# First expert slot routed by its own short chain, token statistics stored beside the rows, next expert's loads held

### Which function is being tuned?

```python
x = x + mix(layernorm(x))
x = x + cross_attention(ctx, layernorm(x))
h = layernorm(x)                                  # 800 tokens x 512
route = sigmoid(h @ Wr + br)                      # 800 x 8
expert = argmax(route, axis=1)
for e in range(8):
    y += (expert == e)[:, None] * (gelu(h @ W1[e]) @ W2[e])   # 512 -> 2048 -> 512
return x + y * max(route, axis=1)
```

### What does the change do?

- The table in HBM gets three more columns for each token (mean, inverse deviation, gate), rows of 515 numbers instead of 512. The columns are stored by two small transfers, one for tiles 0 to 5 and one for tile 6. The gathered rows hold them, and the matmul chain that made `sm` is gone; the gate's maximum and sigmoid are taken in two parts (`G`) ahead of the end of the logits.
- The first slot's token list is made by a chain of its own: the rank among expert 0's tokens (`rank0`), a one-hot of it, seven matmuls with two columns, `idx0`. The general list comes after the first rows are normalised. The slots' bounds `ctl` are copied before, and not after, the general list.
- The loads of expert 1's weights wait for the first normalised rows; the loads and splits of expert 0's pieces 3 to 6 come one place sooner, and the load of piece 7 stands behind the stores of the statistics.
- The last tile's output product (`Y 6`) is cut after five heads, with the logits of tile 4 and the transposes of tile 5 between; the numbers of `keep_running` matmuls change; copies of the first slot's rows move from VectorE to ScalarE.

Sizes, semaphores, the zero row and buffers are left out of the diff.

```diff
-NREC = 2 + E
+NREC = 3 + E
+DX = D + 3
...
-    d_tok = dram("scr_tokens", (NTOK + 1, D))
+    d_tok = dram("scr_tokens", (NTOK + 1, DX))
...
-            ("Y", 3), ("A", 3), ("B", 3), ("H", 0), ("Y", 4), ("A", 4), ("B", 4), ("T", 3), ("H", 1),
-            ("Y", 5), ("A", 5), ("L", 3), ("B", 5), ("T", 4), ("H", 2), ("Y", 6), ("A", 6), ("B", 6), ("L", 4),
-            ("T", 5), ("T", 6), ("L", 5), ("L", 6)]
+            ("H", 0), ("H", 1), ("Y", 3), ("A", 3), ("B", 3), ("H", 2), ("Y", 4), ("A", 4), ("B", 4), ("T", 3), ("H", 3),
+            ("Y", 5), ("A", 5), ("L", 3), ("B", 5), ("T", 4), ("Y", 6), ("L", 4), ("T", 5), ("y", 6), ("A", 6), ("B", 6),
+            ("L", 5), ("T", 6), ("G", 0), ("L", 6), ("G", 1)]
+    gate_tiles = [slice(0, NT - 1), slice(NT - 1, NT)]
...
-                if b >= 4:
-                    load_weights(0, 0, range(b, b + 1))
+                if b < NT - 1:
+                    load_weights(0, 0, range(b + 1, b + 2))
+            whole = (NT - 1) * P
+            sp.wait_ge(s_gate, 1)
+            sp.dma_start(d_tok[0:whole, D:D + 3].rearrange("(t p) v -> p t v", p=P), rec[:, 1:NT, 0:3],
+                         allow_slow_non_contiguous=True).then_inc(s_x2out[1], 16)
+            sp.wait_ge(s_gate, 2)
+            sp.dma_start(d_tok[whole:NTOK, D:D + 3], rec[0:TLAST, NT, 0:3]).then_inc(s_x2out[1], 16)
             sp.wait_ge(s_yd, NT)
             sp.dma_start(first_last[:], w_src(*pieces[NW - 1][:1], 0, pieces[NW - 1][1])).then_inc(s_w[(NW - 1) % 4], 16)
+            sp.wait_ge(s_x3g, 1)
...
-                pool.wait_ge(s_x2out[k], 16 * ((NT + 1 - k) // 2))
+                pool.wait_ge(s_x2out[k], 16 * ((NT + 1 - k) // 2 + 2 * k))
...
-            gather(idx[:, 0:1])
+            gather(idx0[:])
+            pool.wait_ge(s_idx, 2)
...
+                        heads = range(HEADS)
+                        if b == NT - 1:
+                            heads = heads[5:] if what == "y" else heads[:5]
+                        for h in heads:
                             pe.wait_ge(s_otl, ot_done(half * HEADS + h))
                             last = split_products(pe, zbank[b % 2][0:r, :],
                                                   [((ot_h[:, h, cols], ot_l[:, h, cols]), (wo_h[:, h, :], wo_l[:, h, :]))],
                                                   h == 0, h == HEADS - 1)
-                        last.then_inc(s_yd, 1)
+                        if HEADS - 1 in heads:
+                            last.then_inc(s_yd, 1)
...
-            keep_running(bank[3], wsh[0][:, 0, :], 18)
+            keep_running(bank[3], wsh[0][:, 0, :], 5)
             for b in range(NT):
                 if b % HALF == 0:
                     pe.wait_ge(s_ohi, b // HALF + 1)
                 r = tile_rows(b)
-                last = pe.matmul(bank[2][:, 0:NSLOT], ohp[0:r, b, :], ohi[0:r, b, :], start=b == 0, stop=b == NT - 1)
+                last = pe.matmul(bank[5][:, 0:2], ohp[0:r, b, :], tokr[0:r, b, :], start=b == 0, stop=b == NT - 1)
             last.then_inc(s_tp, 1)
-            keep_running(bank[3], wsh[0][:, 0, :], 3)
-            pe.wait_ge(s_ohv, 1)
-            for b in range(NT):
-                r = tile_rows(b)
-                last = pe.matmul(bank[5][:, 0:3 * NSLOT], ohp[0:r, b, :].bitcast(F32), ohv[0:r, b, :, :].rearrange("p v s -> p (v s)"),
-                                 start=b == 0, stop=b == NT - 1)
-            last.then_inc(s_tp, 1)
-            keep_running(bank[3], wsh[0][:, 0, :], 16)
+
+            keep_running(bank[3], wsh[0][:, 0, :], 20)
...
-            keep_running(bank[3], wsh[0][:, 0, :], 5)
+            for b in range(NT):
+                if b % HALF == 0:
+                    pe.wait_ge(s_ohi, b // HALF + 3)
+                r = tile_rows(b)
+                last = pe.matmul(bank[6][:, 0:NSLOT], ohp[0:r, b, :], ohi[0:r, b, :], start=b == 0, stop=b == NT - 1)
+            last.then_inc(s_tp, 1)
+            keep_running(bank[3], wsh[0][:, 0, :], 2)
...
+                    elif what == "G":
+                        act.wait_ge(s_lm, k + 1)
+                        act.activation(rec[:, gate_tiles[k].start + 1:gate_tiles[k].stop + 1, 2], lmx[:, gate_tiles[k]],
+                                       ACT.Sigmoid).then_inc(s_gate, 1)
...
-            high_weights(0, 3)
-            act.wait_ge(s_lm, 1)
-            act.activation(vals[:, :, 2], lmx[:], ACT.Sigmoid).then_inc(s_gate, 1)
             act.wait_ge(s_yd, NT)
-            for q in range(4, NW):
+            high_weights(0, 4)
+            for q in range(5, NW):
                 high_weights(0, q)
+            act.wait_ge(s_gat, 16)
+            act.copy(pg[:], gat[:, D + 2:D + 3])
+            act.copy(x2g[:], gat[:, 0:D]).then_inc(s_gfree, 1)
             tokens(0)
...
+                    elif what == "G":
+                        ch.add(dve.reduce_max(lmx[:, gate_tiles[k]], rec[:, gate_tiles[k].start + 1:gate_tiles[k].stop + 1,
+                                                                         3:NREC], AX))
+                        tally(s_lm)
...
+            def norm_tokens(n):
+                dve.wait_ge(s_gat, n * 16 + 16)
+                ch.add(dve.tensor_scalar(x3g[:], gat[:, 0:D], gat[:, D:D + 1], gat[:, D + 1:D + 2], ALU.subtract, ALU.mult))
+                tally(s_x3g)
+
+            def keep_tokens(n):
+                ch.add(dve.tensor_copy(x2g[:], gat[:, 0:D]))
+                ch.add(dve.tensor_copy(pg[:], gat[:, D + 2:D + 3]))
+                tally(s_gfree)
...
+            ch.add(dve.tensor_tensor(rank0[:], bank[0][:, 0:NT * E].rearrange("p (b e) -> p b e", e=E)[:, :, 0], upto[:, 0, 0:NT],
+                                     ALU.add))
+            ch.join()
+            ch.add(dve.scalar_tensor_tensor(rank0[:], rank0[:], 1.0, oh[:, 0:NT, 0].bitcast(F32), ALU.add, ALU.mult))
+            ch.join()
+            for part in range(2):
+                bs = slice(part * HALF, min((part + 1) * HALF, NT))
+                n = [P, bs.stop - bs.start, P]
+                ch.add(dve.tensor_tensor(ohp[:, bs, :], iota[:, 1:P + 1].unsqueeze(1).broadcast_to(n),
+                                         rank0[:, bs].unsqueeze(2).broadcast_to(n), ALU.is_equal))
+                tally(s_ohi)
...
+            dve.wait_ge(s_tp, 1)
+            ch.add(dve.tensor_scalar(idx0[:], bank[5][:, 0:1], float(NTOK), None, ALU.add))
+            tally(s_idx)
+            low_weights(0, 4)
...
+            ch.add(dve.tensor_copy(ctl[:], slot_of[:]))
+            tally(s_ctl)
...
+            norm_tokens(0)
...
             positions(1)
             tally(s_ohi)
-            dve.wait_ge(s_gate, 1)
-            ch.add(dve.tensor_tensor(ohv[t], ohs[t].unsqueeze(2).broadcast_to([P, NT, 3, NSLOT]),
-                                     vals[t].unsqueeze(3).broadcast_to([P, NT, 3, NSLOT]), ALU.mult))
-            tally(s_ohv)
-            dve.wait_ge(s_tp, 1)
-            ch.add(dve.tensor_scalar(idx[:], bank[2][:, 0:NSLOT], float(NTOK), None, ALU.add))
+            split_tokens(0)
+            dve.wait_ge(s_tp, 2)
+            ch.add(dve.tensor_scalar(idx[:], bank[6][:, 0:NSLOT], float(NTOK), None, ALU.add))
             tally(s_idx)
-            ch.add(dve.tensor_copy(ctl[:], slot_of[:]))
-            tally(s_ctl)
-            low_weights(0, 3)
-            dve.wait_ge(s_tp, 2)
-            ch.add(dve.tensor_copy(sm[:].rearrange("p s v -> p v s"),
-                                   bank[5][:, 0:3 * NSLOT].rearrange("p (v s) -> p v s", v=3)))
-            ch.join()
-
-
             dve.sem_inc(s_yo, 1)
...
-            low_weights(0, 4)
-            norm_tokens(0)
-            keep_tokens(0)
-            split_tokens(0)
             low_weights(0, 5)
             low_weights(0, 6)
             low_weights(0, 7)
-            slots(dve, slot, ch, 4)
+            dve.wait_ge(s_gfree, 1)
+            slots(dve, slot, ch, 3)
```

More of the change, by code:

```diff
@@ L234, in build @@
     tokv = mem("tokv", [P, NT])
-    iota = mem("iota", [P, P])
+    iota = mem("iota", [P, P + 1])
     before = mem("before", [P, P])
@@ L375, in build @@
     mem.at = raw_at
-    gat = mem("gat", [P, D])
+    gat = mem("gat", [P, DX])
     x3g = mem("x3g", [P, D])
@@ L382, in build @@
     mem.at = tables_at
-    cur = mem("cur", [P, 3])
     pg = mem("pg", [P, 1])
     idx = mem("idx", [P, NSLOT], I32)
-    sm = mem("sm", [P, NSLOT, 3])
+    idx0 = mem("idx0", [P, 1], I32)
+    tokr = mem("tokr", [P, NT, 2], F32R)
+    rank0 = mem("rank0", [P, NT])
     idc = mem("idc", [P, 2], I32)
@@ L404, in build @@
     slot_of = mem("slot_of", [P, 2, E])
-    vals = mem("vals", [P, NT, 3])
     ohs = mem("ohs", [P, NT, NSLOT])
@@ L408, in build @@
     assert mem.at <= mem.where(zf)
-    mem.at = end_b
-    ohv = mem("ohv", [P, NT, 3, NSLOT])
     s_x = [sem(f"s_xin{b}") for b in range(B)]
@@ L449, in build @@
         "s_mvx", "s_rsx", "s_csp", "s_cs", "s_xtb", "s_x2t", "s_lp", "s_lr"))
-    s_lm, s_gate, s_oh, s_rk, s_ohi, s_ohv, s_tp, s_idx, s_ctl = (sem(n) for n in (
```

(63 more changed lines are left out.)

### What does the profiler show before the change?

One profiled execution on the slowest core, in us unless ns is written; L12 is line 12 of the kernel. 1 busy time (PEld: TensorE's weight loads), 2 busy tenths in 40 slices (PEclk: granted clock), 3 DMA queues, 4 the chain that ended last, 5 costly groups with the idle time before them and its releaser, 6 DMA issues.

```text
span 1047.8 us, 18264 instructions
## 1 busy us (share of the span) xinstructions
PE 1026.5 (98%) x6115; PEld 938.2 (90%) x6116; DVE 811.1 (77%) x1401; ACT 560.6 (53%) x1108; POOL 112.4 (11%) x95
## 2 busy tenths in 40 slices
PE   8999999999999999999999999999999999999997
PEld 7979998999999999999999999998977887788886
DVE  7888666888979889798897987675668956847992
ACT  3525565545545455454554445672455846837871
POOL 2622200000000000000000000000111210211221
PEclk9999999999999999999999999999999999999999
DMA  8433984344323433234332343488258955946970
GB/s 274 125 119 129 313 293 168 84 166 125 107 94 94 169 124 108 93 95 169 123 109 93 95 139 131 149 286 310 91 174 284 353 214 183 344 165 227 359 265 22
DMA packets 108533, 182.45 MB, mean 174 GB/s; under 512 B 31742, under 2 KB 50686, under 8 KB 106576
## 3 DMA queue, kind: packets, MB, share of 16 engines
q1 hardware_dynamic: 106816, 177.45, 50.2%
q0 software_dynamic: 1680, 4.53, 1.2%
HBM read 145.84 MB, written 37.10 MB: 175 GB/s over the span
## 4 chain that ended last, share of the span: by engine, by line
PE 77%; DVE 8%; DMA 5%; issue 4%; ACT 3%; SPq 1%; DVEq 0%; ACTq 0%; POOL 0%; POOLq 0%
PE bank L636 22%; PE bank L638 22%; PE bank L637 22%; PE bank L1156 4%; DMA stage<-in_W 2%; PE bank L1297 1%; PE bank L1143 1%; PE bank L1174 1%; DMA w<-in_WoT 1%; PE bank L1141 1%; PE bank L1173 1%; DVE wsl L1616 1%; ACT wsh L1472 1%; SPq L675 1%; DVE hs L1685 1%
## 5 line engine op out<-in xcount | busy, mean ns | idle before, releaser
L636 PE MATMUL bank<-pt_h,xn_h 128*128 128x256 f32 (+1 forms) x576 | 167.2, 290 | 0.0
L638 PE MATMUL bank<-pt_h,xn_l 128*128 128x256 f32 (+1 forms) x576 | 164.8, 286 | 0.0
L637 PE MATMUL bank<-pt_l,xn_h 128*128 128x256 f32 (+1 forms) x576 | 164.7, 286 | 0.0
L1616 DVE TENSOR_TENSOR wsl<-stage,wsh 128x2048 fp32r<-128x2048 f32 x63 | 143.3, 2289 | 22.2 <-ACT wsh L1472 20.0
L636 PE MATMUL bank<-xt_h,qt_h 128*128 128x410 f32 (+1 forms) x384 | 136.4, 355 | 0.8 <-ACT pr L1427 0.8
L637 PE MATMUL bank<-xt_l,qt_h 128*128 128x410 f32 (+1 forms) x384 | 134.1, 349 | 0.0
L638 PE MATMUL bank<-xt_h,qt_l 128*128 128x410 f32 (+1 forms) x384 | 134.1, 349 | 0.0
L1472 ACT CAST wsh<-stage 128x2048 fp32r<-128x2048 f32 x63 | 120.6, 1917 | 17.3 <-PE bank L638 11.2
L636 PEld LDWEIGHTS bank<-pt_h,xn_h 128*128 128x128 f32 x576 | 109.0, 189 | 0.8
L637 PEld LDWEIGHTS bank<-pt_l,xn_h 128*128 128x128 f32 x576 | 109.1, 189 | 0.0
L638 PEld LDWEIGHTS bank<-pt_h,xn_l 128*128 128x128 f32 x576 | 109.0, 189 | 0.0
(11 more groups left out here) (262 smaller groups left out, 2425.3 us busy)
## 6 DMA issues: line engine op xcount, KB each, us to landing
stage<-in_W SPq DMA_DIRECT2D x63, 1024.0 KB, 6.9
scr_q<-st SPq DMA_DIRECT2D x16, 800.0 KB, 4.3
qf<-scr_q SPq DMA_DIRECT2D x8, 1600.0 KB, 6.6
zr<-scr_z SPq DMA_DIRECT2D x16, 800.0 KB, 5.6
scr_z<-zf SPq DMA_DIRECT2D x7, 1600.0 KB, 5.2
rt<-in_ctxT SPq DMA_DIRECT2D x7, 1444.0 KB, 12.9
raw<-in_ctx SPq DMA_DIRECT2D x8, 768.0 KB, 4.5
mrow<-scr_rows SPq DMA_DIRECT2D x14, 361.0 KB, 3.9
```

What stands on the lines that cost most here:

```text
L636: pe.matmul(dest, lh, rh, start=start and k == 0, stop=False)
L637: pe.matmul(dest, lh, rl, start=False, stop=False)
L638: last = pe.matmul(dest, ll, rh, start=False, stop=stop and k == n - 1)
L1616: return dve.tensor_tensor(dst, src, high.bitcast(F32), ALU.subtract)
```

### What were the times without the change?

| what | before |
| --- | --- |
| time, median of 3 runs | 1048.16 us |
| the profiled execution's own time | 1049.56 us |
| its span in the profile | 1047.8 us |
| PE busy | 1026.5 us (98%) |
| DVE busy | 811.1 us (77%) |
| ACT busy | 560.6 us (53%) |
| DMA, mean | 174 GB/s |
| chain that ended last | PE 77%, DVE 8%, DMA 5%, issue 4%, ACT 3% |
| last logits written to first matmul of the first slot | 774.2 to 792.7 us |

### Faster or slower?

The kernel needs nearly the same time, 0.25% less.

The changed kernel takes 1046.03 us, the median of 14 runs; the kernel before takes 1048.85 us in the 14 runs beside it. The ratio is 0.9975 with a 95% interval of 0.9964 to 0.9987, so 2.6 us are gained, somewhere between 1.4 and 3.8.

What follows compares the result with a forecast made beforehand. Between last logits and first slot, one chain from the counts' scan to the first matmul was taken to bound the time. The sum, 2.5 to 3.5 us with about 0.3 from the tail, gave 3.3 less: 1044.9 us, range 1043.0 to 1047.6.

Steps and rivals of the forecast that it cites:

- The first gather: From the scan's end to the gather's start, with the first slot's own list: 3.9 us instead of 6.9, 3.0 us less.
- The gather itself: The transfer of the first slot's rows stays at 5.34 us, with rows 12 bytes longer.
- Removing the statistics matmuls: These matmuls and their copy were hidden behind the gather, so taking them out wins nothing.
- The reordered tail: Ahead of the counts, the new order and the earlier maximum may bring 0.3 to 1 us more; about 0.3 counted.
- a microsecond won: From the first slot's first matmul on, TensorE is nearly always busy, so time gained before it should mostly stay gained.
- the other path that the prediction named: After the first slot's start: VectorE's last expert 0 splits, then expert 1's 7.42 us load; splits shift about 2.5 us, not 3.
- Holding expert 1's first load: Making this weight load wait costs nothing, as it is released about when it was before or sooner.
- The strongest way to the other side: Gather waits for 12-byte statistics stores, piece-7 load behind them; landing 5 us after the list gives 1050 us; slower: chance 0.11.

### Why was the prediction right, and where it missed?

The forecast was 3.3 us less, and 2.6 us were measured (1.4 to 3.8). That is a gain of 0.25%, just inside the band of 0.3% to which the prediction gave a chance of 0.38; it gave 0.51 to a larger gain.

The main cause is the first slot's own list together with the hold, the new wait of expert 1's first load for the first normalised rows; neither does it alone. The own list brought those rows at +40.1 us instead of +42.8 ("+" counts from the start of the last split of the attention output, `ot_l`, in the same profile, as the profiled execution of the changed kernel was 1.74 us late there). With the general list put first again and the hold kept, the kernel was 0.9 us below the kernel before; with the own list and no hold, it was 1.5 us above it; with neither, 2.6 us above; with both, 2.6 us below. So by the middle values the hold is worth 4.1 us beside the own list and 3.6 us without it, and the own list 1.7 us with the hold and 1.1 without.

In both pairs that differ by the hold the intervals lie apart, so that part is shown. In the pairs that differ by the own list they overlap, and two more kernels with both, one with a copy put back in each slot and one with the last tile's product uncut, were only 1.3 and 1.1 us below the kernel before. So the worth of the own list is not shown by the times alone. It rests on the traces: the last slot's output came at +290.3 to +292.5 us in the four kernels that have both, and at +294.2 to +296.3 us in the four that lack one or both, the kernel before among them. Each of these is a single execution.

Step by step:

- The first gather was to start 3.0 us sooner. It did where the clock was full: 2.8 to 3.0 us sooner in four variants that keep the own list. In the changed kernel's profile it was 2.1 us. There the clock was at half, and the five filler matmuls (`keep_running`) ahead of the list's took 2.48 us, against 1.40 us in a variant that had the full clock there.
- The gather itself was to stay at 5.34 us. Nearly: it took 4.6 to 4.8 us wherever expert 1's load was held, with rows 12 bytes longer.
- Removing the statistics matmuls was to win nothing. This was not tested by itself; the kernel with the general list and the hold, which lacks them too, was 0.9 us below the kernel before, with an interval from 2.6 below to 0.7 above.
- The reordered tail was to bring 0.3 to 1 us more. The traces show nothing of it. From the last attention split to the scan of the counts it was 30.15 us before, 30.30 after, and 30.16 with the last product uncut. The logits of tile 4 and the transposes of tile 5 stand 1.28 us in the middle of that product, and what is won behind it is no more. The kernel with the product uncut was slower than the changed kernel by 1.5 us at the middle, with overlapping intervals; its trace ended no later (+291.2 us against +292.5).
- From the first matmul on, a microsecond won was mostly to stay won. Half right: the gain stayed, but it didn't come along the first matmuls. At the first gelu the changed kernel was 0.3 us behind the kernel before: 1.29 us of idle TensorE ahead of the slot and seven matmuls at half clock had eaten the gain. Yet at the second slot's rows it was 1.4 us ahead and at the end 2.0. By the traces the gain went along the other path that the prediction named, VectorE's last splits of expert 0 and expert 1's loads behind them. The rows below show it, first before and then after: the split of piece 7, the second slot's normalised rows and the last slot's output.

```profile
796.47 2.29 DVE L1616 TENSOR_TENSOR wsl<-first_last,wsh 128x2048 fp32r<-128x2048 f32 x1
...
810.74 0.55 DVE L2046 TENSOR_SCALAR x3g<-gat,cur 128x512 f32<-128x512 f32 x1 [0.15 <-DVE cur L2043]
...
1041.18 0.75 DVE L2078 SCALAR_TENSOR_TENSOR yo<-bank,pg,x2g 128x512 f32<-128x512 f32 x1 [3.99 <-PE bank L638]
```

```profile
796.06 2.29 DVE L1634 TENSOR_TENSOR wsl<-first_last,wsh 128x2048 fp32r<-128x2048 f32 x1
...
811.04 0.54 DVE L1982 TENSOR_SCALAR x3g<-gat 128x512 f32<-128x512 f32 x1
...
1040.89 0.75 DVE L2101 SCALAR_TENSOR_TENSOR yo<-bank,pg,x2g 128x512 f32<-128x512 f32 x1 [4.00 <-PE bank L638]
```

- On this path the split of piece 7, the last 1 MB of expert 0's weights, started at +47.7 us instead of +49.8, and the second slot's rows were normalised at +62.6 instead of +64.1. With the general list put first the split of piece 7 fell back to +49.5 us, and without the hold to +49.8. The prediction had 2.5 us for this path; 2.1 us were measured at the split, and 1.4 us at the second slot's rows in the changed kernel's trace, 1.9 to 2.7 in three variants. This is the term of the sum that came out smaller. The point of 3.3 us also adds the 3.0 us of the list and 0.3 us of the tail; with the 2.5 us that the prediction itself put on this path, its sum would have been 2.8.
- The first matmuls are not out of the account. In the changed kernel the chain that ended last runs over the first slot's matmuls on TensorE until 806.6 us, and ScalarE's next weight split then waits 0.30 us for them, as its row shows:

```profile
806.88 1.92 ACT L1485 CAST wsh<-stage 128x2048 fp32r<-128x2048 f32 x1 [0.30 <-PE bank L638]
```

- So the two paths lie close there. With seven filler matmuls instead of two ahead of the slot, the first gelu came 2.3 us sooner than in the changed kernel, the chain ran over the splits and a load of 7.70 us instead, and the second slot's rows came 1.2 us sooner. The time stayed at 2.5 us below the kernel before (0.6 to 4.3), so a gain from it is neither shown nor excluded.
- Holding expert 1's first load was to cost nothing, as it is released about when it was before. The instant is right, 788.80 us before and 789.45 after, 1.1 us sooner on the common scale. What the step failed to see is what the hold is for. The change also moves the split of piece 3 ahead of the routing, so the split of piece 4 ends at +36.6 instead of +42.0 us and would let the load out while the gather runs. In the kernel before, the later split had kept the load back until 0.6 us before the gather landed, without any wait for it. Without the hold the change was 1.5 us slower than the kernel before (-0.1 to 2.9 us). That the sum came near thus hangs on a wait whose worth the prediction had not seen. The split of piece 4 in the kernel before, which ends at 788.63 us:

```profile
786.34 2.29 DVE L1616 TENSOR_TENSOR wsl<-stage,wsh 128x2048 fp32r<-128x2048 f32 x1
```

- The strongest way to the other side was to be stores of statistics that land late. It didn't come about. The two stores, issued at 776.1 and 777.1 us, took 2.4 and 1.9 us and had landed by 779.1 us, 3.3 us ahead of the list. The danger lay in the load, which the prediction had set aside.

What stays open: how much of the 2.6 us the lighter slots bring (with the copy put back in each, 1.3 us below the kernel before, -0.5 to 3.1), and whether taking away the hold costs more than the 2.7 us that the gather grows (4.1 us at the middle, 1.3 to 6.7 by the ends of the intervals).

### What carries over to other kernels?

When work is moved forward, ask which loads it releases, and put them on the timeline beside the latency-bound transfer of that moment: a buffer freed 5.3 us sooner lets a 1 MB load into a gather's way here unless it is held, and without the hold the kernel was 4.1 us slower by the middle values, more than the 2.6 us that the whole change wins. An order that keeps two transfers apart by accident has to be replaced by a wait when that order goes. And where two paths lead into a loop, read from the second turn which of them carries a gain: here the first gelu came 0.3 us later than before, and the second slot's rows 1.4 us sooner.

### What did the runs show of the hardware?

A gather of 264 KB (128 rows of 515 numbers) took 4.6 to 4.8 us with no load issued beside it, and 7.3 and 7.4 us with a 1 MB load on the other queue, though it had been started 1.5 and 1.6 us before the load: an earlier start gave it no right of way. A load that was about to land did not show: in four of the five kernels with the hold and the changed rows, expert 0's last piece landed 0.9 to 3.0 us after the gather's start, and the gather took 4.6 to 4.8 us all the same. The Trainium skill, "DMA: Bandwidth & Descriptors", section "Queues, rings and completion order", says that each DMA engine takes turns between the queues that have work, a packet at a time. The two traces agree with that in so far as the gather grew, to 7.3 and 7.4 us from 4.6; no trace here shows the order of the packets.

TensorE's granted clock fell to half (1.2 GHz of 2.4) in the changed kernel at 776 us, after small transposes, eight-column logits and 0.36 us of idle time, and came back only at 786 us, though filler matmuls ran for most of that time. In the kernel before it fell at 773 us and was back soon after 776. With the general list first, behind the same tail, it stayed full throughout: the same instructions met different clocks in different executions. The first slot's first matmuls went at 0.43 us instead of 0.23 in the changed kernel and in four of its six variants; they went at full clock with seven fillers ahead of the slot, and with the general list first and the hold. Full clock there, with seven fillers, brought no gain at the end that these runs could show: 2.5 us below the kernel before (0.6 to 4.3), against 2.6.

Before its first slot, TensorE idled 1.29 us in the changed kernel with nothing to wait for in the profile, and ScalarE 1.21 us at the same place; by the kernel's text both read the slot's bounds there, and no run separates that cause. With seven fillers in TensorE's queue the idle time was gone. In three variants with two fillers it was 0.28 to 0.36 us: there the two ran at half clock and took 1.22 us instead of 0.74.
